# Decoder layer with a mixture of experts: GpSimd's weight remainders ahead of the last layer-norm pair, the last row transposes one expert later, the first experts' sums in another order

## The edit

On GpSimd the remainder of the third expert's second weights, and the leading part and remainder of the fourth's, go from behind the last pair's layer norm to ahead of it. The input split of the last two tiles and the second router's exponential go from ahead of and behind all the others to the middle: experts 4 and 5, split, exponential, experts 6 and 7. The transposes, the copy and the logits of the last pair's rows go from step 3 to step 4. On VectorE the first router's second pick and gates go ahead of one and two remainders, and the sums of experts 0 to 3 go to other places: that of expert 0 behind the four remainders of step 3, those of 1 and 3 inside steps 4 and 5, and that of 2 at the end of step 4, ahead of the second router's logits.

```diff
-        GATES0_STEP, EXP1_STEP, EXP2_STEP, ROWS_STEP, W2_ACT = 2, 5, 6, 7, 3
+        GATES0_STEP, ROWS0_STEP, EXP1_STEP, EXP2_STEP, ROWS_STEP, W2_ACT = 2, 4, 5, 6, 7, 3
...
@@ ScalarE @@
                 leading((g + 1) * FC - 1)
-                if g == GATES0_STEP + 1:
+                if g == ROWS0_STEP:
                     yT_copy(UNITS + 3)
...
@@ VectorE @@
             remainder(3)
+            router_second(0)
             remainder(4)
-            router_second(0)
+            router_gates(0)
             remainder(5)
             remainder(6)
-            router_gates(0)
             remainder(7)
             residual(UNITS + 2)
...
                     if g == GATES0_STEP and n % FC == 0:
                         rows_copy(0)
-                    if g in (GATES0_STEP + 1, GATES0_STEP + 2) and n % FC == 1:
-                        add_expert(2 * g - 6)
-                if g == GATES0_STEP + 1:
-                    add_expert(1)
+                    if g in (ROWS0_STEP, ROWS0_STEP + 1) and n % FC == 1:
+                        add_expert(2 * (g - ROWS0_STEP) + 1)
+                if g in (ROWS0_STEP - 1, ROWS0_STEP, ROWS0_STEP + 1):
+                    add_expert(2 * (g - ROWS0_STEP + 1))
+                elif g > ROWS0_STEP:
+                    add_expert(g - 1)
+                if g == ROWS0_STEP:
                     router_logits(1)
-                elif g > GATES0_STEP:
-                    add_expert(g - 1)
...
@@ GpSimd @@
                 if p > LPAIRS:
                     split_input(2 * q - 2)
                     split_input(2 * q - 1)
+                if p == PAIRS - 1:
+                    w2_remainder(W2_ACT - 1)
+                    w2_leading(W2_ACT)
+                    w2_remainder(W2_ACT)
                 pool.wait_ge(mv_ready, 2 * (p + 1))
...
-            split_input(TILES - 2)
-            split_input(TILES - 1)
-            w2_remainder(W2_ACT - 1)
...
-            for e in range(W2_ACT, E):
+            for e in (W2_ACT + 1, W2_ACT + 2):
                 w2_leading(e)
                 w2_remainder(e)
+            split_input(TILES - 2)
+            split_input(TILES - 1)
             router_exp(1)
+            for e in range(W2_ACT + 3, E):
+                w2_leading(e)
+                w2_remainder(e)
```

More of the change, by code:

```diff
@@ L1457, in w2_remainder, with w2_leading @@
                                         ALU.subtract).then_inc(w2_lo_ready, 1)
+            def w2_leading(e):
+                pool.wait_ge(w2_in[e], 16)
+                nc.gpsimd.tensor_copy(w2_hi[:, e].rearrange("p k d -> p (k d)"), raw(E + e)).then_inc(w2_hi_ready, 1)
             for p in range(PAIRS):
@@ L1492, in _ @@
                     w2_remainder(1)
-            split_input(TILES - 2)
-            split_input(TILES - 1)
-            w2_remainder(W2_ACT - 1)
-            def w2_leading(e):
-                pool.wait_ge(w2_in[e], 16)
-                nc.gpsimd.tensor_copy(w2_hi[:, e].rearrange("p k d -> p (k d)"), raw(E + e)).then_inc(w2_hi_ready, 1)
             def router_exp(c):
```

## What the kernel has to compute

```python
def _moe(x, rw, rb, w1, b1, w2, b2):
    xf = x.reshape(T, D)
    router_weights = jax.nn.softmax(xf @ rw + rb, axis=-1)
    topw, topi = jax.lax.top_k(router_weights, K)
    topw = jax.nn.softmax(topw, axis=-1)
    combine = jnp.zeros((T, E), xf.dtype).at[jnp.arange(T)[:, None], topi].add(topw)
    h = jax.nn.gelu(jnp.einsum('td,edf->etf', xf, w1) + b1[:, None, :], approximate=False)
    eo = jnp.einsum('etf,efd->etd', h, w2) + b2[:, None, :]
    out = jnp.einsum('etd,te->td', eo, combine)
    return out.reshape(x.shape)
x = _layernorm(x + _attn(x, x, x, sa_wq, ..., True), ln1_g, ln1_b)
x = _layernorm(x + _attn(x, encoder_output, encoder_output, ca_wq, ..., False), ln2_g, ln2_b)
x = _layernorm(x + _moe(x, router_w, router_b, e_w1, e_b1, e_w2, e_b2), ln3_g, ln3_b)
```

## Baseline

| | |
|---|---|
| time, median of 3 runs | 192.47 us (192.18 to 192.63) |
| the profiled execution | 192.47 us, span 190.7 us |
| PE busy | 167.6 us (88%) |
| DVE busy | 149.5 us (78%) |
| ACT busy | 129.4 us (68%) |
| POOL busy | 90.7 us (48%) |
| chain that ended last | PE 47%, DVE 18%, ACT 11%, POOL 11%, issue 7%, DMA 3% |
| PE between 96 and 100 us, and between 100 and 104 us | busy 0.67 and 1.78 us of 4, granted clock 0.90 and 0.50 |
| PE between 140 and 175 us | busy 35.00 us of 35, granted clock 1.00 |

### Its profile

How to read it: one execution, slowest core, us unless ns; L and a number is a source line. 1 busy time by engine, 2 the same in 40 slices (tenths; PEclk the granted TensorE clock), 3 DMA queues, 4 the chain that set the end, 5 groups by cost and what they waited for, 6 DMA issues and landing times.

```text
span 190.7 us, 4757 instructions
## 1 busy us (share of the span) xinstructions
PE 167.6 (88%) x1766; PEld 123.5 (65%) x1766; DVE 149.5 (78%) x288; ACT 129.4 (68%) x237; POOL 90.7 (48%) x128
## 2 busy tenths in 40 slices
PE   7998998999989997998925989997999999999820
PEld 3655675465647667775814857875888888888810
DVE  4786999989988996887820099989979998667890
ACT  3549677687869756979880247958987888898100
POOL 7399967887996843960759947400000200000020
PEclk9999999999999999999995899999999999999985
DMA  4376341324314000030001491000077010000001
GB/s 120 104 180 167 75 129 27 101 61 131 91 35 113 3 3 0 3 110 0 2 0 55 153 302 49 0 0 0 3 186 257 2 32 27 0 0 0 2 0 55
DMA packets 16310, 12.29 MB, mean 64 GB/s; under 512 B 2920, under 2 KB 12944, under 8 KB 16288
## 3 DMA queue, kind: packets, MB, share of 16 engines
q1 hardware_dynamic: 14672, 11.28, 20.7%
q10 hardware_dynamic: 1616, 0.72, 1.4%
HBM read 10.91 MB, written 0.56 MB: 60 GB/s over the span
## 4 chain that ended last, share of the span: by engine, by line
PE 47%; DVE 18%; ACT 11%; POOL 11%; issue 7%; DMA 3%; DVEq 0%; SPq 0%; ACTq 0%; POOLq 0%
PE probsT_ps L971 10%; DVE h_lo L1218 5%; PE scores_ps L765 4%; PE scores_ps L950 4%; PE scores_ps L948 4%; PE scores_ps L949 4%; PE probsT_ps L887 3%; ACT probs L605 3%; PE dve_ps L971 3%; DVE probsT L1230 3%; DVE probsT L1233 3%; ACT h_hi L597 3%; POOL xn L1475 3%; POOL w_lo L1487 2%; DMA vals<-gates_dram 2%
## 5 line engine op out<-in xcount | busy, mean ns | idle before, releaser
L605 ACT ACTIVATE probs<-scores_ps,bias_cols 128x512 f32<-128x512 f32 x64 | 43.8, 693 | 22.7 <-PE scores_ps L950 17.8
L1218 DVE TENSOR_TENSOR h_lo<-probs,h_hi 128x512 fp32r<-128x512 f32 x64 | 42.3, 697 | 10.3 <-ACT h_hi L597 10.1
L597 ACT CAST h_hi<-probs 128x512 fp32r<-128x512 f32 x64 | 38.0, 623 | 0.0
L1518 POOL TENSOR_TENSOR rstd<-ve,neg_half 128x2 f32<-128x2 f32 (+1 forms) x3 | 2.8, 923 | 61.2 <-DVE ve L1257 61.2
L948 PE MATMUL scores_ps<-y2T_hi,w_hi 128*128 128x512 f32 (+1 forms) x66 | 26.0, 394 | 0.3 <-ACT probs L605 0.3
L949 PE MATMUL scores_ps<-y2T_lo,w_hi 128*128 128x512 f32 (+1 forms) x66 | 25.4, 385 | 0.0
L950 PE MATMUL scores_ps<-y2T_hi,w_lo 128*128 128x512 f32 (+1 forms) x66 | 25.4, 385 | 0.0
L1103 DVE TENSOR_REDUCE top<-scores_ps 128x16 f32<-128x1024 f32 (+1 forms) x16 | 17.3, 1084 | 3.5 <-PE scores_ps L765 1.8
L971 PE MATMUL probsT_ps<-h_hi,w_hi 128*128 128x512 f32 (+1 forms) x48 | 18.7, 390 | 1.1 <-DVE h_lo L1218 0.9
L1230 DVE SCALAR_TENSOR_TENSOR probsT<-probsT_ps,bias_cols,vals 128x512 f32<-128x512 f32 (+1 forms) x12 | 8.4, 701 | 12.6 <-DMA vals<-gates_dram 12.1
L971 PE MATMUL probsT_ps<-h_lo,w_hi 128*128 128x512 f32 (+1 forms) x48 | 18.0, 375 | 0.0
(11 more groups left out here) (174 smaller groups left out, 349.5 us busy)
## 6 DMA issues: line engine op xcount, KB each, us to landing
vals<-gates_dram SPq DMA_DIRECT2D x16, 256.0 KB, 5.0
raw_sb<-in_L_xattn_e_w SPq DMA_DIRECT2D x8, 256.0 KB, 2.8
x_sb<-in_L_xattn_e_w SPq DMA_DIRECT2D x8, 256.0 KB, 2.8
res<-in_x SPq DMA_DIRECT2D x8, 64.0 KB
ctx_sb<-in_ctx ACTq DMA_DIRECT2D x2, 256.0 KB, 5.8
spread<-keysT SPq DMA_DIRECT2D x32, 16.0 KB
out<-x_sb SPq DMA_DIRECT2D x8, 64.0 KB
x_sb<-in_x SPq DMA_DIRECT2D x1, 256.0 KB, 3.1
```

The source lines that it names most:

```text
L597: nc.scalar.copy(h_hi[:, n % (2 * FC), :], h_raw[:, n % 4, :]).then_inc(h_hi_ready, 1)
L605: nc.scalar.activation(h_raw[:, n % 4, :], up_bank(n), ACT.Gelu, bias=bias_cols[:, i:i + 1]).then_inc(gelu_ready, 1)
L1218: nc.vector.tensor_tensor(h_lo[:, slot, :], h_raw[:, n % 4, :], h_hi[:, slot, :].bitcast(F32), ALU.subtract).then_inc(h_lo_ready, 1)
```

## A guess before measuring

TensorE was taken to bound this stretch, with three idle times of other cause. Its terms, -7.4 (waits and clock) - 0.9 (router) - 0.6 (small waits) + 0.7 (charge), made -8.2 us: 184.3 us, range 182.0 to 187.2.

## Timing with the edit

Faster: a run takes 3.7% less time than it did.

The changed kernel takes 185.44 us (185.27 to 185.62, 4 runs), against 192.55 us before on the same chip: 7.1 us less. The ratio is 0.9625, with a 95% interval of 0.9593 to 0.9657. The span fell from 190.7 to 183.9 us.

A forecast was written before the change was run, and what follows sets the result against it.

The forecast's parts named there:

- a second-weight remainder: TensorE's 4.23 us stand at the third expert's second-weight product, to go once GpSimd makes that remainder in its earlier idle gap.
- the last pair's rows: TensorE's 1.32 us stand for the last pair's normalized rows, to go by turning those rows one expert later.
- the low clock behind them: After the long wait nine products took 3.93 us at the lower clock; about 1.9 us lost, to be regained.
- the earlier router work: First router's work earlier on VectorE: takes most of the 0.9 us TensorE wait ahead of the first gate transpose.
- smaller waits: Small TensorE waits behind 110 us, spared as earlier-released loads shorten VectorE's gate-row wait and first sums finish on time: 0.6 us.
- the charge against the gain: 0.7 us added for last logits waiting for ScalarE's copy and second router's work coming when VectorE has two extra sums.
- The strongest way to the other side: Second chunk's GpSimd exponential gets late logits; VectorE and seventh product wait some 9 us, about 193.5 us; slower overall: 0.02.

## Review

### Why the prediction was right in the main, and 1.1 us off

- **The waits and the low clock.** The prediction, 184.3 us against the measured 185.44, said that TensorE loses 4.23 us to a second-weight remainder, 1.32 us to the last pair's rows and about 1.9 us to the low clock behind them, and that the change gives all 7.4 us back. The trace after has none of the three. The main cause of the measured 7.1 us is that the third expert's remainder and the fourth's leading part and remainder are made ahead of the last pair's statistics, in time in which GpSimd was idle. With that move alone the kernel took 187.95 us, ratio 0.9744; with all the rest of the change and without it 190.45 us, ratio 0.9862. The 1.32 us belong to the later row transposes: with the early remainders alone, that wait stood as before. A further wait goes with the early remainders: the buffers come free earlier, so SyncE's loads no longer hold up the gate rows, and VectorE's wait for those falls from 12.1 us to none (0.2 us with that move alone, 5.5 us with all but that move).
- **The neighbours of that move.** The prediction took 0.9 us for the earlier router work and 0.6 us for smaller waits. When the first product of the sixth expert begins, TensorE was 9.4 us further on than before (9.7 less the 0.3 that it had at 82 us, ahead of the change), where the terms of the prediction make 8.9. The router's new place took 0.7 us off TensorE's wait for the first gates (0.93 to 0.24 us), but it was worth more, for a reason that the prediction didn't give: with the router work back in its old place the kernel took 187.71 us, ratio 0.9717 against the changed kernel's 0.9625, about 1.8 us more with an uncertainty of over 1 us. There the early remainders on GpSimd held up VectorE's remainder (1.42 us in place of 0.69) and a router operation (1.07 us in place of 0.16), and ScalarE waited 3.3 us for them in place of 1.0.
- **The step that failed: the charge against the gain.** The prediction charged 0.7 us, for late logits and for the second router's work beside extra sums. Measured are 2.6 us: TensorE's lead shrinks from 9.7 to 7.1 us between the sixth expert's first product (`up`) and the second gate transpose, by a new wait of 2.06 us ahead of the seventh expert's second product (`down`) and about 1.5 us of low clock behind it, less the wait of 1.0 us at the second gate transpose, which no longer shows. The 9.4 us gained less these 2.6 leave 6.8 us. The span fell by as much, from 190.7 to 183.9 us: the 0.3 us that TensorE was ahead at 82 us are lost again behind its last product. The logits are not in the 2.6 us, as they come ahead of that stretch, and their part was small (TensorE was busy 3.87 of the 4 us from 100 to 104 us, in which they come). The loss comes from GpSimd: the last two experts' second weights now run right behind the exponential, beside the router's chain on VectorE, and stretch it from 3.2 to 5.3 us. With that GpSimd work left out the kernel took 183.09 us and the wait and the low clock were gone. The prediction had allowed that VectorE might slow GpSimd's moved work (some 5 us in place of 3); it took 3.3 us, and the slowing that cost time went the other way, GpSimd holding up VectorE.
- **Why it had been hidden before.** In the kernel before, the same GpSimd work, from 100.9 to 111.7 us, ran for the most part while VectorE stood 12.1 us waiting for the gate rows (until 110.06 us), so it had little to collide with: one sum took 1.41 us in place of 0.69. With the wait gone, the same 288 VectorE instructions took 156.2 us in place of 149.5; without GpSimd's second weights from the third expert on they took 149.8 and the kernel 181.80 us.
- **The strongest way to the other side** was an exponential so late that VectorE and the seventh product wait 9 us, for about 193.5 us (184.3 and 9 make 193.3). It is there in kind: the wait did come ahead of the seventh down product. But VectorE stood only 0.7 us for the exponential.

What stays open: how much of the 3.6 us between the changed kernel and the one without GpSimd's weights an order of the work could regain. One order was tried, with the seventh expert's work ahead of the exponential and the eighth's behind the difference of the picks; it took 185.98 us, as both pieces fell on the same chain again. The exponential's 5.8 us stand on that chain too, and no run moved them alone, so what their place costs is not shown.

### What to carry to other kernels

A long wait of one engine hides collisions of another: ahead of removing it, look at what runs beside it, and cost what will run beside the waiting engine once it doesn't wait. GpSimd work of the kind that held VectorE here, the casts and subtractions of 128x512, belongs next to VectorE stretches that are off the critical path. A chain of tiny VectorE operations with two SBUF inputs is the worst neighbour, since each 0.19 us link can be held for the rest of a 1.3 us operation. And of a change in several parts, price the parts together: the reordered router, priced at 0.9 us by its own wait, was worth about 1.8 us beside the early remainders.

### What the runs showed of the hardware that was not expected

- VectorE's operations with two SBUF inputs are held until GpSimd's cast or subtraction in flight ends: 128x32 ones went from 0.19 to as much as 1.12 us, a 128x512 one from 0.69 to 1.78. GpSimd's side is held too: its 128x512 cast took 0.61 us alone and 1.07 us beside VectorE's remainders. VectorE reductions with one SBUF input kept their 0.19 us throughout.
- Not every GpSimd operation holds VectorE. Beside the exponential (a power of 128x32 values, 5.82 us) VectorE's 128x512 remainders and sums took 0.68 to 0.73 us, and beside the power in the last pair's layer norm (2.81 us) the remainders took 0.67 us.
- TensorE's granted clock fell from the 2.4 GHz level to the 1.2 GHz one behind the 2.06 us wait (0.74 from 120 to 124 us as a mean), but not behind a wait of 1.56 us at the same place in the kernel with the first router put back (1.00 throughout). The low clock cost 1.5 us, nearly as much as the wait. The length of the wait alone did not settle it: in the changed kernel with the three early GpSimd operations back in their old places the clock fell behind a wait of 1.78 us (0.72 from 96 to 100 us) and not behind the next one of 1.95 us (1.00 from 104 to 112 us).
